# The conv at the seam with early weights, and two W1 parts loaded between memory and x

## The diff under test

- The conv's weights wait for the W1 total once and for GpSimd's signs of their four chunks, not for the quantised chunks.
- W1's first two parts are loaded after group 0's memory and before its x. W1 has 9 parts instead of 10: one of four chunks, and four of one.
- VectorE sums three of the small parts instead of two, and the work on b1 comes ahead of x. The first W1 chunk is quantised in three cuts.
- The conv's rows are normalised and turned earlier (after chunk 11 instead of 13). VectorE adds up the conv's result later, before group 1's last tile. The first of the W2 sides on ScalarE now comes after chunk 13 and the second after chunk 15, and the moves of group 0 are spread among the W2 sides.
- There are 18 warm-up matmuls between the W1 sums instead of 30.

```diff
-W1_PARTS = (2, 2, 2, 2, 2, 2, 1, 1, 1, 1)
+W1_PARTS = (2, 2, 2, 2, 4, 1, 1, 1, 1)
-DVE_PARTS = ((6, 8), (3, 4))
+DVE_PARTS = ((5, 6, 7), (3, 4))
-W1_SUM_ORDER = (0, 1, 2, 3, 4, 5, 6, 7, 8, 9)
-W1_SUM_WARM = (0, 0, 0, 8, 8, 6, 3, 3, 2, 0)
+W1_SUM_WARM = (0, 0, 0, 10, 0, 5, 3, 0, 0)
+W1_FIRST_CUTS = ((0, 1), (1, 2), (2, CD))
+CONV_TURN_AT = 11
+W1_PARTS_BEFORE_X = 2
+W2_SIDES_AFTER = (13, 15)
-C_ALL = 32
+C_ALL = 64
...
             load_memory(0, 1)
-            for j in range(HALVES):
-                load_x(0, j)
             for j, (f, n) in enumerate(zip(W1_FIRST, W1_PARTS)):
+                if j == W1_PARTS_BEFORE_X:
+                    for half in range(HALVES):
+                        load_x(0, half)
                 load_weights(w1_raw, w1, f, n, w1_loaded[j])
...
             for k in range(CD):
 
-                sp.wait_ge(w1_quant, (k + 1) * RATE)
+                if k == 0:
+                    sp.wait_ge(total_ready, 1)
+                sp.wait_ge(w1_signs_made, (k + 1) * RATE)
                 sp.dma_start(conv_wt[:, k * RATE:(k + 1) * RATE, :].rearrange("p r d -> p (r d)"), conv_w[k]).then_inc(
...
-            for j in range(2):
+            for j in range(3):
                 abs_sum_w1(j)
             root(1, 0, T, 2 * T)
-            for j in range(2, 4):
-                abs_sum_w1(j)
+            abs_sum_w1(3)
...
-                if c == CF - 3:
+                if c == CONV_TURN_AT + 1:
 
                     act.wait_ge(conv_turned, 1)
...
-                if c >= CF - 2:
-                    side_w2(c - (CF - 2))
-            for c in range(2, CF):
+                if c in W2_SIDES_AFTER:
+                    side_w2(W2_SIDES_AFTER.index(c))
+            for c in range(len(W2_SIDES_AFTER), CF):
                 side_w2(c)
-                if c == 7:
+                if c == 5:
                     root(0, T, 2 * T, 3 * T + 1)
-                if c == 12:
+                if c == 13:
                     root(1, T, 2 * T, 4 * T + 1)
-            for t in range(T):
-                move(0, t)
+                if 6 <= c < 6 + T:
+                    move(0, c - 6)
...
             dve.wait_ge(total_ready, 1)
-            quantise_w1(0, slice(0, DH)).then_inc(w1_half_quant, 1)
-            quantise_w1(0, slice(DH, D)).then_inc(w1_quant, 1)
+            for first, end in W1_FIRST_CUTS:
+                quantise_w1(0, slice(first * P, end * P)).then_inc(w1_first_quant, 1)
...
-            more_w2(2)
-            dve.wait_ge(conv_done, 1)
-            dve.wait_ge(conv_bias_loaded, DMA)
...
+            more_w2(len(W2_SIDES_AFTER))
+
+            def sum_conv():
+                dve.wait_ge(conv_done, 1)
+                dve.wait_ge(conv_bias_loaded, DMA)
...
+            for t in range(T):
+                if t == T - 1:
+                    more_w2(1)
+                    sum_conv()
+                    after(added)
...
-                    pe.wait_ge(h32_ready, CF)
+                    pe.wait_ge(h32_ready, CF - MM1_BANKS + MM2_BANKS)
...
             for c in range(CF):
                 layer1(0, c)
-                if c == 11:
+                if c == CONV_TURN_AT:
                     w2_total()
-                if c == CF - 3:
-
-                    pe.wait_ge(conv_norm, 1)
...
+                    turn_conv()
+            conv()
```

More of the change, by code:

```diff
@@ L180, in xattn_ffn_program @@
         w2_sides_made = sem("w2_sides_made")
-        w1_half_quant = sem("w1_half_quant")
+        w1_first_quant = sem("w1_first_quant")
         w1_quant = sem("w1_quant")
@@ L381, in _ @@
                     abs_sum_w2(c // 2)
-                if c == 7:
+                if c == 4:
                     root(0, CONV, CONV + 1, 2 * T + 1)
-                if c == CF - 3:
+                if c == CONV_TURN_AT + 1:
                     act.wait_ge(conv_turned, 1)
@@ L529, in _ @@
             memory_scales(0, 1)
+            link(nc.vector.tensor_scalar(b1_over[:, :], b1, -B1_CAP, 0.0, ALU.add, ALU.max))
+            after(link(nc.vector.tensor_scalar(b1_s[:, :], b1, B1_CAP, -B1_CAP, ALU.min, ALU.max)))
+            nc.vector.tensor_scalar(b1_s[:, :], b1_s[:, :], SCALE, None, ALU.mult).then_inc(b1_capped, 1)
             for t in range(T + 2):
@@ L548, in _ @@
                 abs_sum_w1(j)
-            link(nc.vector.tensor_scalar(b1_over[:, :], b1, -B1_CAP, 0.0, ALU.add, ALU.max))
-            after(link(nc.vector.tensor_scalar(b1_s[:, :], b1, B1_CAP, -B1_CAP, ALU.min, ALU.max)))
-            nc.vector.tensor_scalar(b1_s[:, :], b1_s[:, :], SCALE, None, ALU.mult).then_inc(b1_capped, 1)
             dve.wait_ge(total_ready, 1)
-            quantise_w1(0, slice(0, DH)).then_inc(w1_half_quant, 1)
-            quantise_w1(0, slice(DH, D)).then_inc(w1_quant, 1)
+            for first, end in W1_FIRST_CUTS:
+                quantise_w1(0, slice(first * P, end * P)).then_inc(w1_first_quant, 1)
             for c in range(1, WQ_LEAD):
@@ L569, in _ @@
                     quantise_w1(c + WQ_LEAD).then_inc(w1_quant, 1)
-                if c == 6:
+                if c == 3:
                     dve.wait_ge(windows_loaded, DMA)
                     variance(0, CONV, stats(0, CONV, conv_rows[:, :]))
-                elif c == 8:
+                elif c == 6:
                     inverse_root(0, CONV, CONV + 1, 3)
@@ L588, in _ @@
                     minus_threshold(1)
-            more_w2(2)
-            dve.wait_ge(conv_done, 1)
-            dve.wait_ge(conv_bias_loaded, DMA)
[L592 to L598, removed]
+            more_w2(len(W2_SIDES_AFTER))
+            def sum_conv():
+                dve.wait_ge(conv_done, 1)
+                dve.wait_ge(conv_bias_loaded, DMA)
+                so_far = conv_bias[COMP_AT:P, :]
+                for r in reversed(range(RATE)):
+                    if r < RATE - 1:
+                        dve.wait_ge(conv_summed, RATE - 1 - r)
+                    nc.vector.tensor_tensor(conv_sum[COMP_AT:P, :], ps[1][r * STRIP:(r + 1) * STRIP, :], so_far,
+                                            ALU.add).then_inc(conv_summed, 1)
+                    so_far = conv_sum[COMP_AT:P, :]
             for j in range(HALVES):
@@ L614, in _ @@
                 more_w2(1)
[L616 to L620, removed]
-            for t in range(T):
+            added = link(add_memory(1, T - 1))
+            for t in range(T):
+                if t == T - 1:
+                    more_w2(1)
+                    sum_conv()
+                    after(added)
+                    dve.wait_ge(conv_summed, RATE)
+                    comp_rows = x1[COMP_AT:P, 1, T - 1, :]
+                    nc.vector.scalar_tensor_tensor(comp_rows, conv_sum[COMP_AT:P, :],
+                                                   consts[COMP_AT:P, C_COMP:C_COMP + 1], comp_rows, ALU.mult,
+                                                   ALU.add).then_inc(x1_made, 1)
                 dve.wait_ge(x1_made, T + t + 1)
@@ L626, in _ @@
                 last = made
-                more_w2(1)
+                if t < T - 1:
+                    more_w2(1)
             variance(1, 2 * T - 1, last)
@@ L678, in w1_threshold @@
                 last = nc.tensor.matmul(po[0][:, 0:1], thr_units[:, :], wsum[:, 0, j:j + 1], start=False,
-                                        stop=(j == W1_SUM_ORDER[-1]))
-                if j == W1_SUM_ORDER[-1]:
+                                        stop=(j == len(W1_PARTS) - 1))
+                if j == len(W1_PARTS) - 1:
                     last.then_inc(total_ready, 1)
@@ L709, in layer1 @@
                     pe.wait_ge(xt_ready, (g + 1) * T)
-                    if g == 0:
-                        pe.wait_ge(w1_half_quant, 1)
                 elif g == 0:
-                    pe.wait_ge(w1_quant, c + 1)
+                    pe.wait_ge(w1_quant, c)
                 for k in range(CD):
-                    if n == 0 and k == CD // 2:
-                        pe.wait_ge(w1_quant, 1)
+                    if n == 0:
+                        for piece, (first, _) in enumerate(W1_FIRST_CUTS):
+                            if first == k:
+                                pe.wait_ge(w1_first_quant, piece + 1)
                     for part in (xt_hi, xt_lo):
@@ L762, in _, with turn_conv, conv @@
                 warm_up(WARM_TURN)
-            for j, count in zip(W1_SUM_ORDER, W1_SUM_WARM):
+            for j, count in enumerate(W1_SUM_WARM):
                 w1_threshold(j)
                 warm_up(count)
+            def turn_conv():
+                pe.wait_ge(conv_norm, 1)
+                for k in range(CD):
+                    last = nc.tensor.transpose(ps[0][:, k * P:(k + 1) * P], conv_rows[:, k * P:(k + 1) * P], ident[:, :])
+                last.then_inc(conv_turned, 1)
+            def conv():
+                pe.wait_ge(conv_t_ready, 1)
+                for k in range(CD):
+                    pe.wait_ge(conv_w_loaded[k], DMA)
+                    for r in range(RATE):
```

(10 more changed lines are left out.)

## The computation

```python
def _layernorm(x, axis=-1, eps=1e-05):
    m = jnp.mean(x, axis=axis, keepdims=True)
    v = jnp.var(x, axis=axis, keepdims=True)
    return (x - m) / jnp.sqrt(v + eps)

# memory: x normalised, shifted by the 77 context rows; the last rows of the
# low half are a conv of stride 4 over the oldest short rows
compression = lax.conv_general_dilated(old_memory, conv_w, window_strides=(rate,), padding='VALID', dimension_numbers=('NWC', 'WIO', 'NWC')) + conv_b
...
x = x + _L0_xattn_ref(ctx_1024, _layernorm(x, axis=-1), L0_xattn_conv_w, L0_xattn_conv_b, 1024, 1024, 4)
x = x + _L0_ffn_ref(_layernorm(x, axis=-1), L0_ffn_W1, L0_ffn_b1, L0_ffn_W2, L0_ffn_b2)

# in _L0_ffn_ref
def _quantize(W):
    gamma = jnp.mean(jnp.abs(W))
    return jnp.clip(jnp.round(W / (gamma + EPS)), -1.0, 1.0)
h = jax.nn.relu(jnp.einsum('bsd,fd->bsf', x, _quantize(W1)) + b1)
out = jnp.einsum('bsf,df->bsd', h, _quantize(W2)) + b2
```

## The kernel as it stood

| | before |
|---|---|
| median of 3 runs | 153.34 us (152.38 to 153.44) |
| the profiled execution's own time | 154.21 us |
| its span, slowest core | 152.4 us (cores: 147.8 to 152.4) |
| PE busy (TensorE matmul) | 134.3 us, 88% |
| DVE busy (VectorE) | 105.0 us, 69% |
| ACT busy (ScalarE) | 85.1 us, 56% |
| POOL busy (GpSimd) | 43.6 us, 29% |
| HBM read | 17.12 MB |

### Its profile

One profiled execution on the slowest core, in us unless ns is written; L12 is line 12 of the kernel. 1 busy time (PEld: TensorE's weight loads), 2 busy tenths in 40 slices (PEclk: granted clock), 3 DMA queues, 4 the chain that ended last, 5 costly groups with the idle time before them and its releaser, 6 DMA issues.

```text
span 152.4 us, 1951 instructions; the slowest of 8 cores (147.8 to 152.4 us)
## 1 busy us (share of the span) xinstructions
PE 134.3 (88%) x716; PEld 68.6 (45%) x716; DVE 105.0 (69%) x208; ACT 85.1 (56%) x142; POOL 43.6 (29%) x35
## 2 busy tenths in 40 slices
PE   1009899899999994999999999999999999999990
PEld 1006599344444531244444554444444444444690
DVE  0379896997799975798999739677888759310110
ACT  3004786389977999866914968776777700000000
POOL 3005999999980000000000000000000000897000
PEclk9999999999999999599999999999999999999999
DMA  4899999999999734000000000000000000005611
GB/s 105 248 311 303 341 322 352 331 318 318 329 347 333 262 110 176 0 0 0 4 0 0 0 0 0 6 0 0 0 0 0 0 4 0 0 1 220 261 43 30
DMA packets 5387, 19.35 MB, mean 127 GB/s; under 512 B 609, under 2 KB 865, under 8 KB 4482
## 3 DMA queue, kind: packets, MB, share of 16 engines
q1 hardware_dynamic: 5378, 19.22, 38.4%
HBM read 17.12 MB, written 2.10 MB: 126 GB/s over the span
## 4 chain that ended last, share of the span: by engine, by line
PE 66%; DVE 15%; DMA 9%; ACT 7%; issue 1%; SPq 0%
PE ph L720 21%; PE po L746 14%; PE ph L733 10%; PE po L733 10%; DMA w_raw<-conv_w 5%; DMA consts_xs<-memory_rows 4%; PE ps L691 3%; DVE w_q L495 3%; PE po L819 3%; DVE bn L420 3%; DVE h_parts L507 3%; ACT w_q L317 2%; ACT h_parts L356 2%; ACT h L360 2%; DVE x L454 2%; PE ps L819 2%
## 5 line engine op out<-in xcount | busy, mean ns | idle before, releaser
L720 PE MATMUL ph<-xt_hi,w_q 128*128 128x512 f16 x128 | 48.5, 379 | 0.7 <-DVE w_q L495 0.7
L720 PE MATMUL ph<-xt_lo,w_q 128*128 128x512 f16 x128 | 48.5, 379 | 0.0
L283 POOL TENSOR_SCALAR w_q<-w_raw 128x512 f16<-128x512 f32 x16 | 32.2, 2041 | 10.8 <-DMA w_raw<-w 10.8
L289 POOL TENSOR_TENSOR x<-x,b_all 128x512 f32<-128x512 f32 x8 | 9.8, 1268 | 84.8 <-DVE b_all L657 84.8
L507 DVE TENSOR_TENSOR h_parts<-h,h_parts 128x512 f16<-128x512 f32 x32 | 22.7, 716 | 10.5 <-ACT h L360 10.5
L356 ACT ACTIVATE h_parts<-ph,b_s 128x512 f16<-128x512 f32 x32 | 22.6, 705 | 11.7 <-PE ph L720 11.7
L360 ACT ACTIVATE h<-ph,b_s 128x512 f32<-128x512 f32 x32 | 22.6, 705 | 0.0
L746 PE MATMUL po<-w_q,h_parts 128*128 128x512 f16 x96 | 21.1, 379 | 0.0
L691 PE MATMUL ps<-ident 128*128 128x256 f16 x72 | 12.3, 326 | 9.2 <-DVE x L454 9.2
L720 PEld LDWEIGHTS ph<-xt_hi,w_q 128*128 128x128 f16 x128 | 12.6, 98 | 15.8 <-issue 1.1
L720 PEld LDWEIGHTS ph<-xt_lo,w_q 128*128 128x128 f16 x128 | 12.5, 98 | 14.6
(11 more groups left out here) (75 smaller groups left out, 128.2 us busy)
## 6 DMA issues: line engine op xcount, KB each, us to landing
w_raw<-w SPq DMA_DIRECT2D x8, 512.0 KB, 14.1
w_raw<-conv_w SPq DMA_DIRECT2D x4, 1024.0 KB, 11.7
w_raw<-w SPq DMA_DIRECT2D x3, 1024.0 KB, 19.4
x<-x_rows SPq DMA_DIRECT2D x4, 512.0 KB, 15.7
out_rows<-x SPq DMA_DIRECT2D x7, 256.0 KB, 2.1
consts_xs<-memory_rows SPq DMA_DIRECT2D x3, 512.0 KB, 19.8
w_raw<-w SPq DMA_DIRECT2D x4, 256.0 KB, 15.9
consts_xs<-memory_first_rows SPq DMA_DIRECT2D x1, 528.0 KB, 4.8
```

Of the source, the lines that this page charges most:

```text
L283: nc.gpsimd.tensor_scalar(w1_q[:, c, :], w1_raw[:, c, :], 0.0, SIGN_SIZE, ALU.is_ge, ALU.subtract).then_inc(w1_signs_made, 1)
L720: last = nc.tensor.matmul(z_bank(g, c)[:, :], w1_q[:, c, k * P:(k + 1) * P], part[:, k, :], start=(k == 0 and part is xt_hi), stop=(k == C ...
```

## A guess before measuring

It took two bounds: TensorE's wait for conv weights at the seam, and VectorE's chain to TensorE's turns at the start. For the slowest core -2.15 - 1.7 + 0.6 = -3.2 us gave 150.1 us, range 148.2 to 152.6.

## Measured

The kernel now needs 0.89% more time.

The change made the kernel slower: 154.58 us, median of 4 runs (154.39 to 155.22), against 153.31 us before (152.38 to 153.44). The ratio is 1.0089, 95% interval 1.0051 to 1.0127.

A forecast was written before the change was run, and what follows sets the result against it.

The forecast's parts named there:

- the seam: At the conv: earlier weights return TensorE's 2.15 us wait, and probably 1.7 us of slow matmuls behind it.
- I put the net at +0.6 us: At the start: late x slides VectorE's chain about 2 us, partly offset by fewer warm-up matmuls and a shorter first cut.
- the sign of the 1.7 us: Behind the conv's wait: eight matmuls ran slow, 1.82 and 1.61 us against 0.86 later; full clock probably returns, 1.7 us.
- It should keep ahead of the earlier second layer: After the conv: VectorE, no longer standing before the conv, should stay ahead of the earlier second layer; no size given.
- The strongest way to the other side: x late with the whole 2 us showing at the start, clock dip behind the conv's narrow matmuls, colliding loads: 154 us.

## Afterwards

### Why the prediction was wrong

The prediction was 150.1 us, 2% faster, in a range of 148.2 to 152.6; measured were 154.58 us against 153.31, 0.9% slower. The main cause is the order of the loads at the start: two parts of W1 ahead of x in the one queue make x land late, and the normalised rows, the turns and the quantised weights all wait behind it. With that order alone put into the kernel before, it took 155.7 us against 153.3. With the order taken back out of the changed kernel, ScalarE's root in its old place and TensorE's gaps filled, it took 151.2 us against 153.0; with the order alone taken back it stayed at 154.5 us, since TensorE then ran at half clock on more cores and the root came late. Both the loss at the start and the gain at the seam are real; the loss is the larger. In the prediction's sum two terms failed: the start, put at +0.6 us, cost 1.5 to 2.1 us and about 0.9 us of half clock besides, and the seam, put at -3.85 us, gave 1.0 to 1.35 us. The seam is the larger error in the sum.

Step by step:

- **"I put the net at +0.6 us" at the start: this step failed.** The lateness was forecast at about 2 us for the normalised rows, and 1.4 us of it was written off against fewer warm-up matmuls and a shorter first cut. The first turn came 3.0 us later as a mean of the cores (20.95 against 17.93), and from there to layer 1 took 0.9 us less, so 2.1 us are left (29.00 against 26.88). The 2 us that x itself adds came out near the forecast: from the start of memory's last scale to VectorE's first addition of memory it is 2.3 us as a mean, where it was 0.3 (3.1 us with the order alone changed). The credit was too large: it gave 0.9 us (8.05 against 8.95), since ScalarE's sum of four chunks of W1 (1.90 us on core 0) took TensorE's place in the chain and TensorE waited 0.35 us for it; the prediction had named this sum and given it no price. The rest is memory, which landed later: its last scale started at 10.72 us as a mean against 9.96. That part is hardly the change's, as the kernel with the early weights alone, whose start is that of the kernel before, had 10.59 us, and layer 1 at 27.53 us. Measured from that execution layer 1 came 1.5 us later. So the start cost 1.5 to 2.1 us where the prediction had 0.6.
- **The half clock at the start was not in the sum.** The fewer warm-up matmuls were booked as time saved. With 18 instead of 30 of them and idle gaps of 0.9 us (ahead of the turns) and 0.35 us (ahead of the sum of the large part), a quarter of the cores (8 of 32) ran at the lower clock in layer 1's first matmuls, 1.7 us on each, and every execution had at least one such core (the 1.7 us are read from three cores, the count from the granted clocks). As the slowest core sets the time, this cost about 0.9 us: with ten more warm-up matmuls in those gaps the kernel took 153.7 us, with no dip on any of 72 cores. The gap ahead of the turns is not new: with the order of the loads alone changed, and all 30 warm-up matmuls behind it, it was 0.71 to 0.88 us and none of 32 cores dipped. That the idle time as such is the cause is not shown.
- **The seam: right mechanism, wrong size.** The early weights did take away the 2.15 us wait and the half clock behind it, and no colliding loads showed. But the prediction priced the seam at 3.85 us from one core of one execution. As a mean over the cores, conv to group 1 had taken 35.62 us, and not the 37.05 us of that core; it became 34.27 us, 1.35 less. The prediction also read the spans of too few cores: it took 148 to 149 us for the cores at full clock, but in the same execution core 3 took 150.3 us at 1.000 and core 6 151.9 us at 0.996. Core 6 waited 1.55 us for the conv's weights; without that it would still have taken about 150.3 us, an estimate, against the 148.6 us that a gain of 3.85 us leaves the slowest core. And a clock of 0.989 or lower, the sign of the 1.7 us, stood in only 7 of 23 executions of the kernel before. With the early weights alone the kernel took 152.2 us against 153.3, so about 1 us.
- **"It should keep ahead of the earlier second layer", said of VectorE: wrong.** With the early weights alone TensorE waited 1.2 us (on core 0) for the third quantised W2 chunk, which VectorE made only behind its sum of the conv's result. The changed kernel, which does that sum later, has no such wait, but the turn of group 1 then waited 0.85 us for VectorE's normalised rows. Conv to group 1's layer 1 was 34.27 us on nearly every core of the changed kernel, and also, in the kernel with x first and the gaps filled, on cores where the conv itself took 4.5 us. TensorE's wait ahead of that turn gave the difference back: 0.85 us where the conv took 3.57 us, 0.50 where it took 3.92, none where it took 4.5. So VectorE's chain, with ScalarE's W2 work in it, sets the end of this stage.
- **The strongest way to the other side** (x late with its whole 2 us in sight, a dip behind the conv, colliding loads, 154 us) named the late x, and the time came near it. It put the half clock in the wrong place, and no colliding loads showed, so its nearness is in part luck.

The parts measured one by one are +2.4 us for the order, +0.9 for the dips and -1.0 for the early weights, which makes +2.3. The rest comes from the two stages' other edits: 0.9 us less between the first turn and layer 1, where there was 8.95 and is 8.05, and about 0.6 us less behind the conv, where the early weights alone had 34.83 us and the changed kernel has 34.27. That leaves about +0.8 us; measured were +1.3. The difference of half a microsecond is within the intervals of the single runs, and adding means over the cores to times of the slowest core is rough.

### What to carry to other kernels

Before a load is put ahead of another in one queue, find the first reader of the one that is put back, and look whether its start hangs on data or on work: here the first addition followed the arrival of x at once, and the chain behind it had no slack. Warm-up matmuls that fill time in which TensorE would idle are not a cost; count the gaps that remain when they go. And where the slowest of many cores sets the time, price a stage from all cores, since a wait seen on the slowest one may be that core's alone.

### What the runs showed of the hardware that was not expected

TensorE fell to the lower clock at the start of layer 1 though it had been at work for 15 us with no idle gap longer than 0.9 us on core 0 (warm-ups from 14.62 us, layer 1 at 29.78 us); and it did so on some cores only, with the same instructions: core 2, with gaps of 0.89, 0.88, 0.35 and 0.54 us, kept its clock. The gaps do not tell which core falls. Ahead of the six warm-ups before the turns the three cores that fell had waited least (0.16 us on core 4, no wait listed on cores 0 and 5), the five others 0.51 to 0.98 us. What also differed was the speed of the 24 warm-ups before that: 5.30 us on core 4, 4.45 to 4.89 us on the five others. This is one execution, and no run tests it. Ten small matmuls ahead of layer 1 were enough to keep the clock on all 72 cores. In the kernel before, three cores that waited 1.1, 1.3 and 1.6 us for the conv's weights kept a clock of 1.000.

The eight cores, with the same instructions, also reach the first turn at different times: in the kernel before, the first turn lay between 16.88 and 18.96 us over the eight cores of one execution, a spread of 2 us that the rest of the kernel only carries on, since group 1 takes 55.95 us on every core. Most of it is there as soon as memory's scales are: in that execution the last of them starts between 9.17 us (core 4, the earliest first turn) and 11.09 us (core 6, the latest). Why memory lands at different times was not looked into.
